# A two-layer gated attention and expert kernel: the first layer's weight pieces asked for earlier, and its end joined to the second attention in another order

## The chip, the cores and the metric

One Trainium2 chip runs the kernel on 8 of its cores. Each core computes two of the 16 batches with all of the weights, and the cores exchange nothing. A core has a matrix engine (TensorE, PE in the profile), a vector engine (VectorE, DVE), a scalar engine (ScalarE, ACT), GpSimd (POOL) and a queue engine for transfers (SyncE, SP). The metric is the device time of the slowest core, in microseconds (us).

## The reference, cut to what matters

```python
# x: 16 batches x 256 rows x 128;  ctx: 16 x 64 x 128
for l in (0, 1):
    a = l0_xattn(x, ctx) if l == 0 else l1_xattn(x, ctx)   # l0: 16 heads of 8, causal with rope on; l1: 8 heads of 64
    x = x + tanh(g_xattn[l]) * a
    f = l0_ffn(x) if l == 0 else l1_ffn(x)                 # l0: 4 experts, best 2; l1: 8 experts, best 4, and a shared one
    x = x + tanh(g_ffn[l]) * f
# l1_xattn: rows = layernorm(concat(x, ctx)); q, k, v = rows @ W; q and k divided by their length per head;
#           out = layernorm(softmax(8 q k) v @ Wo)
# expert:   (silu(u @ W1) * (u @ W3)) @ W2, weighted by the router's gate
```

The lines are an outline; what the reader needs of it is the order: attention, experts, attention, experts, with residuals between, and that the second attention needs the finished rows of layer 0 for its queries, keys and values, while the 64 context keys are known from the start.

## The kernel before, in words

A core holds its 512 rows as four tiles of 128 (tiles 0 and 1 are the first batch, 2 and 3 the second). Every product is made in three parts: an operand is split into a rounded high part and the rest as a low part, and high x high, high x low and low x high are summed in a bank. For weights ACT casts the high part (`w_hi`, L843) and POOL subtracts the low part (`w_lo`, L450); for hidden units ACT writes `h_hi` (L922) and POOL `h_lo` (L463). The orders on the five engines are written out by hand and tied by semaphores; each engine works strictly in its own order, so a waiting instruction holds all behind it.

The stages, in order:

1. **The opening** (pass A): the first attention. SP asks for the weights of layer 0's experts in eight pieces of two units (384 KB each) after everything else; ACT's queue loads `first`, `eye` and the context. ACT casts the high parts as the pieces land, between the steps of the attention, and POOL takes 10 low parts (W0_EARLY), 2 more after the rows of layer 0 are normed (W0_NEXT), 4 after the gates, then the attention weights' two pieces `wa_lo`.
2. **Layer 0's experts**: 16 units of 128 hidden columns. PE turns the normed rows (L677), makes up products (L660) and down products (L669). POOL makes `h_lo` of each unit, and of the last five units in turn with a low part for layer 1 (W1_IN_L0). After the last down product ACT copies the sum (`acc`), PE turns it (L709), DVE adds it to the rows (L1262).
3. **The way into the second attention** (pass C): the context's keys and values are multiplied (L626), dummy products follow (L538), DVE norms all four tiles (L1096), PE turns them (L800), ACT writes `kv_hi` (L956), and projections follow in the order of START. Keys and queries are copied out by ACT, squared (L972), summed per head by DVE (L1276), a nine-step reciprocal root is taken on 40 columns (L1064 to L1077; on DVE each step waits for the one before), keys are scaled (L1288), turned, and the first scores made (L761).
4. **Eight slots**, one for each batch and group of heads: scores (L761), maximum and mask on DVE (L1310), exponentials on ACT (L997), scaling on POOL (L471), turns of the weights (L776), values (L792). The scores of slot m+2 are made in slot m, the first half of them ahead of that slot's turns. The second batch's projections and turns lie in RAMP and beside slots 0 and 1.
5. **Layer 1's experts**, 24 units, in the manner of layer 0, and the last residual and store.

## Time and profile before

| | |
|---|---|
| time, median of 3 runs (lowest to highest) | 229.28 us (227.72 to 229.76) |
| the profiled execution | 228.21 us; its slowest core's span 226.4 us |
| spans of cores 0 to 7 | 225.9, 224.6, 224.2, 225.7, 222.5, 226.4, 224.9, 225.9 us |
| busy on core 5, the slowest | PE 83%, DVE 62%, ACT 57%, POOL 53% |
| opening, to the first turns of layer 0 | 30.97 us |
| layer 0, from there to the turns of its sum | 46.28 us |
| from there to the first scores of slot 0 | 20.31 us |
| from there to the turns of slot 4 | 34.61 us |

The profile is of one execution on its slowest core, core 5. Starts are counted from the span's start. An engine's busy share says little here, since each stage has its own slowest engine. What matters is which wait ends last in a stage, and so the stages are read apart, by the start of one instruction at each border.

### The profile page before, as it was taken

How to read it: one execution, taken by the hardware profiler on the slowest of the kernel's cores; microseconds unless marked ns; L12 is line 12 of the kernel's file. 1: busy time of each engine (PE TensorE's matmuls, PEld its weight loads, DVE VectorE, ACT ScalarE, POOL GpSimd, SP SyncE). 2: the span in 40 equal slices, each digit the busy share in tenths (PEclk: the TensorE clock that was granted, in tenths of full speed). 3: DMA queues.
4: the chain of work that ended last, by engine and by line, in shares of the span. 5: the costliest groups of instructions: out<-in, count | busy, mean ns of one | idle time of the engine just before them, and what ended most of it. 6: DMA issues, size and time to landing. Idle time of an engine off the chain costs nothing.

```text
span 226.4 us, 3052 instructions; the slowest of 8 cores (222.5 to 226.4 us)
## 1 busy us (share of the span) xinstructions
PE 188.0 (83%) x929; PEld 131.0 (58%) x929; DVE 141.4 (62%) x410; ACT 129.6 (57%) x277; POOL 120.5 (53%) x129
## 2 busy tenths in 40 slices
PE   0758878879998677877988899679979999999982
PEld 0527646657886433534654575446457788888851
DVE  1776547753656284947696755788577656657541
ACT  3048457966884537869669886640146554554531
POOL 0269332995579600207949998920004856565560
PEclk9995899979999999998899999999999999999996
DMA  5699999300000000000000000000000000000001
GB/s 132 117 283 322 362 310 339 147 0 3 0 0 1 0 1 0 0 0 4 0 0 3 0 0 4 0 0 0 0 3 0 0 1 4 0 0 0 0 0 46
DMA packets 4993, 11.80 MB, mean 52 GB/s; under 512 B 497, under 2 KB 2290, under 8 KB 4850
## 3 DMA queue, kind: packets, MB, share of 16 engines
q1 hardware_dynamic: 4258, 10.07, 14.5%
q0 software_dynamic: 144, 1.18, 1.5%
q10 hardware_dynamic: 576, 0.38, 0.7%
q8 instruction: 7, 0.11, 0.2%
q14 instruction: 8, 0.07, 0.1%
HBM read 11.36 MB, written 0.26 MB: 51 GB/s over the span
## 4 chain that ended last, share of the span: by engine, by line
PE 48%; DVE 18%; ACT 10%; POOL 9%; DMA 6%; issue 5%; SPq 1%; POOLq 1%; DVEq 0%; ACTq 0%
PE bank L660 18%; PE bank L669 10%; DVE sc L1310 4%; DMA w_raw<-in_w 4%; POOL h_lo L463 3%; PE bank L792 3%; PE bank L761 3%; POOL w_lo L450 3%; PE bank L776 2%; ACT sc L997 2%; DMA wA<-in_wA 2%; PE bank L724 2%; PE bank L732 2%; POOL wa_lo L450 2%; PE bank L702 1%
## 5 line engine op out<-in xcount | busy, mean ns | idle before, releaser
L463 POOL TENSOR_TENSOR h_lo<-h,h_hi 128x512 fp32r<-128x512 f32 (+1 forms) x40 | 51.3, 1290 | 47.7 <-ACT h_hi L922 47.7
L450 POOL TENSOR_TENSOR w_lo<-w_raw,w_hi 128x384 fp32r<-128x384 f32 (+1 forms) x40 | 39.2, 1001 | 12.4 <-DVE xn L1183 5.8
L1234 DVE TENSOR_TENSOR h<-act_t,bank 128x512 f32<-128x512 f32 (+1 forms) x38 | 26.0, 688 | 27.8 <-ACT act_t L913 27.8
L913 ACT ACTIVATE act_t<-bank 128x512 f32<-128x512 f32 (+1 forms) x40 | 23.7, 598 | 28.3 <-PE bank L660 28.3
L660 PE MATMUL bank<-xs_hi,w_hi 128*128 128x512 f32 (+1 forms) x80 | 32.1, 401 | 2.8 <-ACT act_t L913 2.3
L660 PE MATMUL bank<-xs_hi,w_lo 128*128 128x512 f32 (+1 forms) x80 | 31.7, 396 | 0.0
L660 PE MATMUL bank<-xs_lo,w_hi 128*128 128x512 f32 (+1 forms) x80 | 31.5, 398 | 0.0
L471 POOL TENSOR_TENSOR sc<-sc,small 128x320 f32<-128x320 f32 x32 | 22.3, 722 | 13.0 <-DVE small L1321 12.4
L1245 DVE TENSOR_TENSOR h<-h,bank 128x512 f32<-128x512 f32 (+1 forms) x38 | 25.8, 687 | 3.7 <-DVE h L1234 0.5
L922 ACT CAST h_hi<-h 128x512 fp32r<-128x512 f32 (+1 forms) x40 | 24.3, 614 | 5.7 <-DVE h L1234 3.7
L997 ACT ACTIVATE sc<-sc,small,rqb 128x320 f32<-128x320 f32 x32 | 20.6, 647 | 8.1 <-DVE small L1314 8.0
L669 PE MATMUL bank<-h_lo,w_hi 128*128 128x512 f32 (+1 forms) x40 | 16.9, 423 | 5.6 <-POOL h_lo L463 5.6
L843 ACT CAST w_hi<-w_raw 128x384 fp32r<-128x384 f32 (+1 forms) x40 | 18.7, 511 | 4.5 <-DMA w_raw<-in_w 4.4
L660 PEld LDWEIGHTS bank<-xs_hi,w_hi 128*128 128x128 f32 (+1 forms) x80 | 15.2, 190 | 7.9 <-ACT act_t L913 3.1
L1310 DVE CUSTOM_DVE_ANT_0 sc<-bank,key_row 128x320 f32<-128x320 f32 x32 | 14.4, 486 | 7.3 <-PE bank L761 7.0
L660 PEld LDWEIGHTS bank<-xs_lo,w_hi 128*128 128x128 f32 (+1 forms) x80 | 15.0, 190 | 3.3
L660 PEld LDWEIGHTS bank<-xs_hi,w_lo 128*128 128x128 f32 (+1 forms) x80 | 15.1, 188 | 3.2
L669 PE MATMUL bank<-h_hi,w_hi 128*128 128x512 f32 (+1 forms) x40 | 16.3, 406 | 0.0
L669 PE MATMUL bank<-h_hi,w_lo 128*128 128x512 f32 (+1 forms) x40 | 16.2, 404 | 0.0
L761 PE MATMUL bank<-kcT,qcT 64*128 64x320 f32 x64 | 12.9, 477 | 3.4 <-DVE small L1310 3.4
L776 PE MATMUL bank<-eye,sc 128*128 128x128 f32 (+1 forms) x96 | 13.5, 296 | 0.3 <-POOL sc L471 0.3
L669 PEld LDWEIGHTS bank<-h_lo,w_hi 128*128 128x128 f32 (+1 forms) x40 | 7.8, 195 | 9.8 <-POOL h_lo L463 8.4
(216 smaller groups left out, 320.1 us busy)
## 6 DMA issues: line engine op xcount, KB each, us to landing
w_raw<-in_w SPq DMA_DIRECT2D x7, 576.0 KB, 18.4
w_raw<-in_w SPq DMA_DIRECT2D x8, 384.0 KB, 10.4
sel<-in_sel POOLq DMA_DIRECT2D x1, 1152.0 KB, 11.2
wa_raw<-in_wa SPq DMA_DIRECT2D x2, 384.0 KB, 15.1
w_raw<-in_w SPq DMA_DIRECT2D x1, 573.0 KB, 20.0
x_res<-in_x SPq DMA_DIRECT2D x2, 128.0 KB, 3.1
wA<-in_wA SPq DMA_DIRECT2D x1, 256.0 KB, 4.3
wo<-in_wo SPq DMA_DIRECT2D x1, 256.0 KB, 14.4
```

What stands on the lines that cost most here:

```text
L450: return pool.tensor_tensor(lo[:, at:at + width], raw[:, at:at + width], hi[:, at:at + width].bitcast(F32), ALU.subtract)
L463: pool.tensor_tensor(h_lo[0:w, u % HS_BUFS, :], h32[0:w, u % H_BUFS, :], h_hi[0:w, u % HS_BUFS, :].bitcast(F32), ALU.subtract).then_inc(S. ...
L471: ins_ = pool.tensor_tensor(p, p, smalls[m % 3][:, 3, it:it + 1].to_broadcast([P, KEYS]), ALU.mult)
L660: mm = pe.matmul(to[0:w, :], wt[:, at:at + w], xt[:, :], start=(q == 0), stop=(q == 2))
L669: mm = pe.matmul(bank[Y_BANK][:, :], wt[0:w, at:at + P], ht[0:w, u % HS_BUFS, :], start=(u == 0 and q == 0), stop=(u == L.units - 1 and q ...
L761: pe.matmul(bank[half][:, 0:KEYS], qcT[part, b, g, t * P:(t + 1) * P], kcT[part, b, g, :], start=True, stop=True).then_inc(c_s, 1)
L913: act.activation(act_t[0:w, u % 2, :], bank[A_BANKS[u % 2]][0:w, :], ACT.Silu).then_inc(S.silu, 1)
L922: act.copy(h_hi[0:w, u % HS_BUFS, :], h32[0:w, u % H_BUFS, :]).then_inc(S.hi, 1)
L997: ins_ = act.activation(s_, s_, ACT.Exp, scale=rqb[:, 1, at:at + 1], bias=small[:, 1, it:it + 1], accum_out=small[:, 2, it:it + 1])
L1234: ins_ = dve.tensor_tensor(h, a, b, ALU.mult)
L1245: dve.tensor_tensor(h, h, bank[G_BANKS[p % 2]][0:w, :], ALU.mult).then_inc(S.gated, 1)
L1310: dve.tensor_tensor_reduce(sc[:, m % 3, it, :], bank[half][:, 0:KEYS], key_row[:, b, :], 1.0, NEG, ALU.add, ALU.max, small[:, 0, it:it + 1 ...
```

## The change

The text has five parts.

1. SP asks for the first two weight pieces ahead of its wait for `wqk`; ACT casts units 0 and 1 ahead of the copy of the turned queries, and 2 and 3 behind the tanh. POOL takes 12 low parts from the point at which it took 10, issues the transfer of `sel` behind the sixth, 3 low parts after the rows and 1 after the gates.
2. The products of the context's keys and values move ahead of layer 0's last two down products, into banks 0 and 3; the square, the sum and a nine-step reciprocal root of eight columns for them stand ahead of layer 0's residual on DVE. The second attention's set-up on DVE (seven instructions) moves to the start of layer 0.
3. The copy, the turns and the residual at the end of a layer go in halves, one batch each, in two banks.
4. Pass C norms, turns and projects the first batch's rows first (keys, then queries, then values); the keys are scaled straight from their banks, four heads at a time. The second batch's root is taken with the first batch's norms; its keys are projected in RAMP, its queries in slot 0, and its other steps move one or two slots on. Dummy products go from three rounds to two, and from a full one to half of one.
5. Four of layer 1's low parts (W1_IN_START) move from the slots to the start of pass C, behind the scaled context keys.

```diff
-W0_EARLY, W0_NEXT, W1_IN_L0 = 10, 2, 5
+W0_AHEAD, W0_EARLY, W0_NEXT, W1_IN_L0, W1_IN_START = 2, 12, 3, 5, 4
...
+        Y_TURNED = (X_BANK, 5)
+        C_BANKS = (A_BANKS[L0.units % 2], B_BANKS[(L0.units - 3) % 3])
...
-        START = [("p", "q", 0), ("p", "q", 1), ("p", "k", 0), ("p", "k", 1), ("tq", 0, 0), ("tq", 0, 2),
-                 ("p", "v", 0), ("p", "v", 1), ("p", "k", 2), ("p", "k", 3), ("tc", 0, 0), ("tk", 0, 0), ("tk", 0, 2)]
-        RAMP = [("p", "q", 2), ("p", "q", 3)]
-
-        BESIDE_SLOT = {0: ([], [("tq", 1, 0), ("tq", 1, 2)]),
-                       1: ([("p", "v", 2), ("p", "v", 3)], [("tk", 1, 0), ("tk", 1, 2)]),
+        START = [("p", "k", 0), ("p", "k", 1), ("p", "q", 0), ("p", "q", 1), ("tc", 0, 0), ("p", "v", 0), ("p", "v", 1),
+                 ("tq", 0, 0), ("tq", 0, 2), ("tk", 0, 0), ("tk", 0, 2)]
+        RAMP = [("p", "k", 2), ("p", "k", 3)]
+
+        BESIDE_SLOT = {0: ([], [("p", "q", 2), ("p", "q", 3)]),
+                       1: ([], [("tq", 1, 0), ("tq", 1, 2)]),
+                       2: ([("tk", 1, 0)], [("tk", 1, 2)]),
+                       3: ([("p", "v", 2), ("p", "v", 3)], []),
                        4: ([], [("o", 0, 0)])}
...
-            sp.wait_ge(wqk_loaded, 16)
-            sp.dma_start(wA[:, 4:6, :], ins["wA"][:, 4:6, :]).then_inc(wvo_loaded, 16)
-            sp.dma_start(line[:, 0:2 * P], ins["line"]).then_inc(line_loaded, 16)
-            sp.dma_start(tiles_x[:, 0], rows_x[:, 0]).then_inc(xr_loaded, 16)
-            sp.dma_start(later[:, :], ins["later"]).then_inc(later_loaded, 16)
             for n, (at, width) in enumerate(W0_PIECES):
+                if n == W0_AHEAD:
+                    sp.wait_ge(wqk_loaded, 16)
+                    sp.dma_start(wA[:, 4:6, :], ins["wA"][:, 4:6, :]).then_inc(wvo_loaded, 16)
+                    sp.dma_start(later[:, :], ins["later"]).then_inc(later_loaded, 16)
+                    sp.dma_start(line[:, 0:2 * P], ins["line"]).then_inc(line_loaded, 16)
+                if n == W0_AHEAD + 2:
+                    sp.dma_start(tiles_x[:, 0], rows_x[:, 0]).then_inc(xr_loaded, 16)
                 sp.dma_start(w0_raw[:, at:at + width], ins["w0"][:, at:at + width]).then_inc(w0_loaded[n], 16)
...
                     if L.down_slot(v) >= L.units:
+                        if L is L0 and v >= L.units - 2:
+                            c_context(v - L.units + 2)
                         down(v)
-                pe.wait_ge(S.y_read, 1)
-                for t in range(TILES):
-                    mm = pe.transpose(bank[X_BANK][:, t * P:(t + 1) * P], acc[:, t * P:(t + 1) * P], eye[:, :])
-                mm.then_inc(S.y_turned, 1)
+                for b in range(NB):
+                    pe.wait_ge(S.y_read, b + 1)
+                    for t in range(2):
+                        a = b * NT + t * P
+                        mm = pe.transpose(bank[Y_TURNED[b]][:, t * P:(t + 1) * P], acc[:, a:a + P], eye[:, :])
+                    mm.then_inc(S.y_turned, 1)
...
+            def turn_rows(b):
+
+                pe.wait_ge(c_xn, b + 1)
+                if b == 1:
+                    pe.wait_ge(c_tq, 2)
...
                 c_scores(0, 0)
+                turn_rows(1)
                 c_scores(0, 1)
-                for t in range(2):
-                    c_work(RAMP[t])
-                    c_scores(1, t)
+                c_scores(1, 0)
+                c_work(RAMP[0])
+                c_scores(1, 1)
+                c_work(RAMP[1])
...
             ffn(L0, w0_hi, w0_lo, lambda u: pe.wait_ge(w0_lo_made, u + 1))
-            c_context()
-            keep_clock_up(3)
+            keep_clock_up(2, to=1)
             pass_c()
...
+                if L is L0:
+                    dve.wait_ge(c_csq, 1)
+                    c_sum(0, sq[:, 1, :])
+                    dve.wait_ge(c_ss, 1)
+                    rsqrt(ss[:, 0, :], H1, least=1e-24, buf=rqb, at=0)
+                    dve.engine_nop().then_inc(c_rq, 1)
...
+                rsqrt(ss[:, n0:n1, :].rearrange("p j h -> p (j h)"), (n1 - n0) * H1, least=1e-24, buf=rqb, at=n0 * H1,
+                      extra=2 if b == 0 else 0)
                 dve.engine_nop().then_inc(c_rq, 1)
-                dve.wait_ge(c_qk, QK_TILES.index(("p", "k", 2 * b + 1)) + 1)
+                if b == 0:
+                    for h0 in (0, H1 // 2):
+                        for t in range(2):
+                            ins_ = scaled(k32[:, t, :], bank_of(("p", "k", t))[:, :], sum_at("k", t), h0, h0 + H1 // 2)
+                        ins_.then_inc(c_kn, 1)
+                    for t in (2, 3):
+                        ins_ = dve.tensor_scalar(xn[:, t, :], tile(t), mv[:, t, 0:1], rqb[:, 1, e0 + t - 2:e0 + t - 1],
+                                                 ALU.subtract, ALU.mult)
+                    ins_.then_inc(c_xn, 1)
+                    return
```

The order of the instructions on POOL in the opening, before (f0_rows and f0_gates stand for layer 0's normed rows and gates):

```order
L499 DMA sel<-in_sel 128x2304 [waits a_q]
L450 TENSOR_TENSOR w_lo<-w_raw,w_hi 128x384 [waits w0_hi_made] x5
L503 TENSOR_TENSOR ctx_lo<-ctx,ctx_hi 128x128 [waits c_ctx_hi]
L450 TENSOR_TENSOR w_lo<-w_raw,w_hi 128x384 [waits w0_hi_made] x5
L450 TENSOR_TENSOR w_lo<-w_raw,w_hi 128x384 [waits w0_hi_made,f0_rows]
L450 TENSOR_TENSOR w_lo<-w_raw,w_hi 128x384 [waits w0_hi_made]
L450 TENSOR_TENSOR w_lo<-w_raw,w_hi 128x384 [waits w0_hi_made,f0_gates]
L450 TENSOR_TENSOR w_lo<-w_raw,w_hi 128x384 [waits w0_hi_made] x3
L450 TENSOR_TENSOR wa_lo<-wa_raw,wa_hi 128x768 [waits wa_hi_made] x2
L463 TENSOR_TENSOR h_lo<-h,h_hi 128x512 [waits f0_hi] x4
```

and now:

```order
L460 TENSOR_TENSOR w_lo<-w_raw,w_hi 128x384 [waits w0_hi_made,a_q]
L460 TENSOR_TENSOR w_lo<-w_raw,w_hi 128x384 [waits w0_hi_made] x5
L511 DMA sel<-in_sel 128x2304
L513 TENSOR_TENSOR ctx_lo<-ctx,ctx_hi 128x128 [waits c_ctx_hi]
L460 TENSOR_TENSOR w_lo<-w_raw,w_hi 128x384 [waits w0_hi_made] x6
L460 TENSOR_TENSOR w_lo<-w_raw,w_hi 128x384 [waits w0_hi_made,f0_rows]
L460 TENSOR_TENSOR w_lo<-w_raw,w_hi 128x384 [waits w0_hi_made] x2
L460 TENSOR_TENSOR w_lo<-w_raw,w_hi 128x384 [waits w0_hi_made,f0_gates]
L460 TENSOR_TENSOR wa_lo<-wa_raw,wa_hi 128x768 [waits wa_hi_made] x2
L473 TENSOR_TENSOR h_lo<-h,h_hi 128x512 [waits f0_hi] x4
```

Two low parts more stand ahead of the rows, one more directly behind them, and three fewer between the gates and `wa_lo`, behind which the first `h_lo` stands.

The order on DVE at the start of layer 0, where before the subtraction `xs_lo` followed the two `xn` rows at once:

```order
L1241 TENSOR_SCALAR xn<-x_res,mv,rs 128x128 x2
L1335 MEMSET key_row 128x256
L1336 TENSOR_SCALAR key_row<-later 128x64
L1335 MEMSET key_row 128x256
L1336 TENSOR_SCALAR key_row<-later 128x64
L1338 TENSOR_SCALAR lno<-later,tg 128x128 x2
L1339 TENSOR_SCALAR qks<-first 128x1
L1310 TENSOR_TENSOR xs_lo<-bank,xs_hi 128x512 [waits f0_x_hi,dve_own]
```

Seven set-up instructions have come between the rows and `xs_lo`.

The order on ACT from slot 0's second exponentials to slot 2's first turns, before (L997 are exponentials, `pcT` copies of turned weights, `qcT` and `kcT` turned queries and keys):

```order
L997 ACTIVATE sc,small<-sc,small,rqb 128x320 [waits c_bias]
L997 ACTIVATE sc,small<-sc,small,rqb 128x320
L979 COPY qcT<-bank 128x512 [waits c_qk_turned] x2
L997 ACTIVATE sc,small<-sc,small,rqb 128x320 [waits c_bias]
L997 ACTIVATE sc,small<-sc,small,rqb 128x320
L1018 COPY ocT<-bank 128x256 [waits c_pv]
L966 COPY v<-bank 128x512 [waits c_projected] x2
L1007 COPY pcT<-bank 128x512 [waits c_p_turned]
L1013 COPY pcT<-bank 64x512 [waits c_p_turned]
L997 ACTIVATE sc,small<-sc,small,rqb 128x320 [waits c_bias]
L997 ACTIVATE sc,small<-sc,small,rqb 128x320
L987 ACTIVATE kcT<-bank,qks 128x2x256 [waits c_qk_turned] x2
```

and now:

```order
L1052 ACTIVATE sc,small<-sc,small,rqb 128x320 [waits c_bias]
L1052 ACTIVATE sc,small<-sc,small,rqb 128x320
L1025 COPY q<-bank 128x512 [waits c_projected]
L1014 ACTIVATE sq<-bank 128x512 [waits c_sums,c_projected]
L1025 COPY q<-bank 128x512 [waits c_projected]
L1014 ACTIVATE sq<-bank 128x512 [waits c_sums,c_projected]
L1052 ACTIVATE sc,small<-sc,small,rqb 128x320 [waits c_bias]
L1052 ACTIVATE sc,small<-sc,small,rqb 128x320
L1073 COPY ocT<-bank 128x256 [waits c_pv]
L1062 COPY pcT<-bank 128x512 [waits c_p_turned]
L1068 COPY pcT<-bank 64x512 [waits c_p_turned]
L1052 ACTIVATE sc,small<-sc,small,rqb 128x320 [waits c_bias]
```

Slot 0 now has copies and squares of two query tiles where it had two copies of turned queries; these have moved to slot 1, in place of the values and the turned keys.

## Rows read from the trace of the kernel before

**Rows 1.** Page, head: the span of the slowest core.

```profile
span 226.4 us, 3052 instructions; the slowest of 8 cores (222.5 to 226.4 us)
```

**Rows 2.** Chain of waits, opening: start us, us, what.

```profile
8.28 8.21 DMA w_raw<-in_w
```

**Rows 3.** Timeline, first turns of layer 0: core 4, then core 5.

```profile
28.94 0.63 PE L677 MATMUL bank<-eye,xn 128*128 128x128 f32 x4 [1.05 <-ACT xn L894]
30.97 0.63 PE L677 MATMUL bank<-eye,xn 128*128 128x128 f32 x4 [1.04 <-ACT xn L894]
```

**Rows 4.** Windows: stretch, busy PE, PEld, DVE, ACT, POOL, clock, DMA share, GB/s.

```profile
20.00:30.00 10.00, 9.13 (x68) 6.21 (x66) 6.79 (x26) 4.95 (x13) 4.58 (x5) 0.79 1.00 335
```

**Rows 5.** Timeline, core 5, start of layer 0: start, us, what [idle before].

```profile
32.25 0.69 DVE L1250 TENSOR_TENSOR xs_lo<-bank,xs_hi 128x512 fp32r<-128x512 f32 x1 [1.93 <-ACT xs_hi L925]
37.94 3.96 POOL L450 TENSOR_TENSOR w_lo<-w_raw,w_hi 128x384 fp32r<-128x384 f32 x4 [5.59 <-DVE g L1220]
42.95 2.30 ACT L922 CAST h_hi<-h 128x512 fp32r<-128x512 f32 x4
46.77 0.50 PE L669 MATMUL bank<-h_lo,w_hi 128*128 128x512 f32 x1 [2.25 <-POOL h_lo L463]
```

**Rows 6.** Timeline, core 5, beside POOL: steps of a two-column rsqrt on DVE.

```profile
145.66 2.90 POOL L450 TENSOR_TENSOR w_lo<-w_raw,w_hi 128x384 fp32r<-128x384 f32 x3
145.69 0.98 DVE L1064 TENSOR_SCALAR rs<-c_mv 128x2 f32<-128x2 f32 x1
148.60 0.16 DVE L1071 TENSOR_TENSOR rs<-rs 128x2 f32<-128x2 f32 x1
```

**Rows 7.** Windows, columns as in rows 4: core 5, then core 4.

```profile
48.00:51.40 3.40, 3.40 (x9) 2.64 (x8) 1.47 (x3) 2.35 (x6) 3.40 (x3) 0.51 0.00 0
45.80:49.20 3.40, 3.40 (x16) 2.74 (x15) 1.65 (x3) 2.98 (x7) 3.40 (x4) 1.00 0.00 0
```

**Rows 8.** Timeline, core 4: turns of layer 0's sum.

```profile
73.75 0.66 PE L709 MATMUL bank<-eye,acc 128*128 128x128 f32 x4 [0.68 <-ACT acc L951]
```

**Rows 9.** Timeline, core 5: end of layer 0.

```profile
74.76 1.27 POOL L463 TENSOR_TENSOR h_lo<-h,h_hi 128x512 fp32r<-128x512 f32 x1
76.08 0.49 PE L669 MATMUL bank<-h_lo,w_hi 128*128 128x512 f32 x1 [1.23 <-POOL h_lo L463]
77.25 0.66 PE L709 MATMUL bank<-eye,acc 128*128 128x128 f32 x4 [0.68 <-ACT acc L951]
```

**Rows 10.** Timeline, core 5: from the residual to the first scores.

```profile
77.94 0.76 DVE L1262 TENSOR_TENSOR x_res<-bank,x_res 128x256 f32<-128x256 f32 x2 [4.77 <-PE bank L709]
81.84 1.11 DVE L1096 TENSOR_SCALAR xn<-x_res,mv,rs 128x128 f32<-128x128 f32 x4
83.71 0.78 ACT L956 ACTIVATE kv_hi<-bank,first 128x512 fp32r<-128x512 f32 x1 [3.50 <-PE bank L800]
90.77 0.69 DVE L1276 TENSOR_REDUCE ss<-sq 128x8 f32<-128x512 f32 x1 [0.30 <-ACT sq L972]
93.58 2.14 DVE L1288 TENSOR_TENSOR k<-k,rqb 128x512 f32<-128x512 f32 x2
97.56 0.81 PE L761 MATMUL bank<-kcT,qcT 64*128 64x320 f32 x4
```

**Rows 11.** Timeline, core 5: slots 0 to 4.

```profile
106.16 2.82 PE L776 MATMUL bank<-eye,sc 128*128 128x128 f32 x12 [0.33 <-POOL sc L471]
110.93 0.49 DVE L1310 CUSTOM_DVE_ANT_0 sc<-bank,key_row 128x320 f32<-128x320 f32 x1 [1.61 <-PE bank L761]
114.75 1.53 PE L776 MATMUL bank<-eye,sc 128*128 128x128 f32 x12
132.17 1.53 PE L776 MATMUL bank<-eye,sc 128*128 128x128 f32 x12
```

**Rows 12.** Lines, core 5, 97.5 to 132.2: count, busy us, mean ns, idle before.

```profile
L972 ACT ACTIVATE sq<-bank 128x512 f32<-128x512 f32 x2 | 1.2, 593 | 0.0
L997 ACT ACTIVATE sc<-sc,small,rqb 128x320 f32<-128x320 f32 x24 | 15.5, 647 | 5.8 <-DVE small L1314 5.8
```

More of the change, by code:

```diff
@@ L390, in build @@
         PROJECTED = [w for w in WORK if w[0] == "p"]
+        KEPT = [w for w in QK_TILES if w[1] == "q" or w in REST]
         def read_of(w):
@@ L517, in _ @@
                     w1_lo_part(u - L0.units + W1_IN_L0)
-            rest = list(range(W1_IN_L0, L1.units))
+            rest = list(range(W1_IN_L0 + W1_IN_START, L1.units))
             pool.wait_ge(c_rq, 1)
+            pool.wait_ge(c_kc, 1)
+            pool.wait_ge(c_lo, 1)
             keys = kc32[:, :].rearrange("p (h c) -> p h c", h=H1)
@@ L523, in _ @@
                 .then_inc(c_kcn, 1)
+            for u in range(W1_IN_L0, W1_IN_L0 + W1_IN_START):
+                if u == W1_IN_L0 + 2:
+                    pool.wait_ge(c_rq, 2)
+                w1_lo_part(u)
             for m in range(SLOTS):
@@ L863, in pass_a @@
                 ins_.then_inc(a_ctxdup, 1)
+                hi_early = 2 * W0_AHEAD
+                for u in range(W0_UNITS):
+                    w0_hi_part(u)
                 act.wait_ge(a_t, 1)
@@ L868, in pass_a @@
                 act.activation(tg[:, :], row("g"), ACT.Tanh).then_inc(gate_ready, 1)
-                hi_early = 5
-                for u in range(hi_early):
+                for u in range(W0_UNITS, hi_early):
                     w0_hi_part(u)
@@ L947, in ffn, with c_context_in, c_inputs, c_square @@
                 if L is L0:
+                    act.wait_ge(c_kvc, 1)
+                    act.activation(sq[:, 1, :], bank[C_BANKS[0]][:, :], ACT.Square).then_inc(c_csq, 1)
                     act.activation(warm[:, :], tg[:, 0:1], ACT.Exp)
                 act.wait_ge(S.down, L.units)
-                act.copy(acc[:, :], bank[Y_BANK][:, :]).then_inc(S.y_read, 1)
-            def c_inputs():
-                act.wait_ge(c_t, 1)
-                for to, done in ((kv_hi, c_hi), (lat32, c_lat32)):
-                    act.activation(to[:, :], bank[7][:, :], ACT.Identity, scale=col("ln_l_w"),
-                                   bias=col("ln_l_b")).then_inc(done, 1)
+                for b in range(NB):
+                    part = slice(b * NT, (b + 1) * NT)
+                    act.copy(acc[:, part], bank[Y_BANK][:, part]).then_inc(S.y_read, 1)
+            def c_context_in():
+                act.copy(kc32[:, :], bank[C_BANKS[0]][:, :]).then_inc(c_kc, 1)
+                act.wait_ge(c_kvc, 2)
+                act.copy(vc32[:, :], bank[C_BANKS[1]][:, :]).then_inc(c_vc, 1)
+            def c_inputs(b):
+                act.wait_ge(c_t, b + 1)
+                act.activation(kv_hi[:, b * NT:(b + 1) * NT], bank[N_BANKS[b]][:, 0:NT], ACT.Identity,
+                               scale=col("ln_l_w"), bias=col("ln_l_b")).then_inc(c_hi, 1)
+            def c_square(w):
+                n = QK_TILES.index(w)
+                act.wait_ge(c_proj, PROJECTED.index(w) + 1)
+                if n >= 1:
+                    act.wait_ge(c_ss, n)
+                act.activation(sq[:, n % 2, :], bank_of(w)[:, :], ACT.Square).then_inc(c_sq, 1)
             def c_work(w):
@@ L1358, in pass_c @@
             def pass_c():
-                dve.wait_ge(S_OF[L0.name].x, NB)
-                row_stats(range(TILES))
-                rows_in(slice(0, TILES), 1.0 + LN_EPS, LN_EPS * LN_EPS).then_inc(c_xn, 1)
-                dve.wait_ge(c_csq, 1)
-                c_sum(0, sq[:, 1, :])
-                c_setup_all()
-                dve.wait_ge(c_lat32, 1)
-                dve.tensor_tensor(kv_lo[:, :], lat32[:, :], kv_hi[:, :].bitcast(F32), ALU.subtract).then_inc(c_lo, 1)
+                residual(L0, 0)
+                dve.wait_ge(S_OF[L0.name].x, 1)
+                row_stats((0, 1))
+                rows_in(slice(0, 2), 1.0 + LN_EPS, LN_EPS * LN_EPS).then_inc(c_xn, 1)
+                residual(L0, 1)
+                c_low(0)
+                dve.wait_ge(S_OF[L0.name].x, 2)
+                row_stats((2, 3))
                 for w in START[:4]:
@@ L1411, in _ @@
             ffn(L1)
+            for b in range(NB):
+                residual(L1, b)
 PER_CORE = ("x", "ctx_1024", "mask_BxS2_bf0", "mask_BxS2_bk0")
```

160 lines of the change are left out of this document (97 added, 63 removed).

## The prediction, made before the changed kernel had run

> **What bounds the kernel now.** I read the page first for the span [rows 1], then the chain of waits, then the timeline of the slowest core, core 5, stage by stage at the borders that front sets; the windows served for the clock and for core 4, which runs the same program and differs only in when its transfers landed. Each stage has its own bound.
>
> In the opening the chain sits for 8.21 us on the first weight piece [rows 2]: ACT's casts stand in its order between the steps of the attention, so the attention waits for the piece. Core 4, whose pieces came early, turned layer 0's rows at 28.94 and core 5 at 30.97 [rows 3]. From 20 to 30 us the transfer engines are busy all the time, at 335 GB/s [rows 4]: no transfer is made earlier without another being made later. In layer 0's start PE waits 2.25 us for the first `h_lo` at 46.77, behind four low parts that POOL began only at 37.94 and two `wa_lo` [rows 5]. PE's clock then falls to its lower level, 1.2 GHz, for one stretch on core 5 (0.51) and not on core 4 (1.00) [rows 7]. Layer 0's last part goes by POOL: the last third product waits 1.23 us for its `h_lo` [rows 9]. The way into the second attention is a chain over DVE, PE and ACT in which nearly nothing overlaps [rows 10]. In the slots PE's orders wait on copies and maxima [rows 11, 12].
>
> **The change part by part.** All in us, on core 5.
>
> *Opening, 30.97 to 29.5: -1.5.* With the first two pieces asked for directly behind `wA`, core 5 should come to what core 4 shows, 28.94. Against that, 768 KB ahead of the small transfers of ACT's queue take 768 KB / 335 GB/s = 2.3 if they delay those in full, and 0 if not; I take 0.6, nearer to nothing because ACT issues its four transfers as its first instructions, and SP the pieces behind two others. Ends: -2.0 and +0.3. The row shows only that the engines as a whole are full. The Trainium skill, page "DMA: Bandwidth & Descriptors", section "Queues, rings and completion order", says that each transfer engine takes turns between the queues with work, a packet at a time; by it pieces and small transfers would share rather than stand in line, and the delay would be near the full 2.3. No row before shows both queues loaded at that moment.
>
> *Layer 0 to its first third product, 15.80 (46.77 - 30.97) to 14.83: -0.97.* Three low parts leave POOL's stretch behind the gates: 3 x 0.99 = 2.97 of 3.96 [rows 5]. The first `h_lo` needs `h_hi` too: ACT casts four from 42.95 in 2.30, so the first ends at 43.53, and an `h_lo` takes 1.27 [rows 9], to 44.8 where now it ends at 46.72. So -1.92, not -2.97: `h_hi` is late next. What gives back: seven set-up instructions now stand ahead of `xs_lo`, and beside them POOL's three parts. Beside a busy POOL a step of two columns took 0.98 on DVE, without it 0.16 [rows 6]. DVE sits idle 1.93 ahead of `xs_lo` [rows 5], so the set-up is free unless it is stretched; if each of three held steps takes one `w_lo`, 2.97 + 0.3 - 1.93 = 1.3. Ends 0 and +1.3; I take +0.95, nearer the held end, since rows 6 show just these neighbours. Everything behind `xs_lo` moves with it.
>
> *To the turns of layer 0's sum: -1.7.* From the first turns to those of the sum core 5 takes 46.28 (77.25 - 30.97), core 4 44.81 (73.75 - 28.94) [rows 3, 8, 9]. The difference, 1.47, is the stretch at 1.2 GHz, which came behind the 2.25 wait. That wait now shrinks to a few tenths, so I take -1.5 (ends 0, and -1.5). The halved copy of the sum gives 0.2 of the 0.68 that PE waits for it [rows 9]. The six context products go into PE's waits for `h_lo`, 1.23 each for the last units [rows 9], and cost nothing; without those waits they would cost six times 3.40 / 16 = 0.21 [rows 7], 1.3.
>
> *Turns to first scores, 20.31 (97.56 - 77.25) to 15.65: -4.66.* Before, by rows 9 and 10: the residual ends at 78.70 (1.45), rows normed 82.95 (4.25), `kv_hi` ends 84.49 (1.54), the fourth sum 91.46 (6.97), the root 93.58 (2.12), scores 97.56 (3.98). After:
> - Residual 1.87. The moved root is one sum of 0.69 and nine steps of 0.16 to 0.2, but two of them meet the last `h_lo` and a `w1_lo` on POOL and take about 1 each [rows 6]; begun near 75.0, it ends near 78.5, where the half turns are there at 77.5, so the residual ends some 0.4 later than now.
> - Two tiles normed instead of four: half of 1.11, and as much off the statistics: 4.25 - 1.0 = 3.25.
> - Turns and `kv_hi` in half size: 1.05.
> - Four squares without copies between: 1.45 until the first keys stand, a square of 0.59 [rows 12], four sums of 0.69: 4.8.
> - The root of 34 columns 2.3, with a step for the second batch's rows.
> - Four heads of two tiles, half of 2.14, then turns and copy: 2.35.
>
> *First scores to the turns of slot 4, 34.61 (132.17 - 97.56) to 39.55: +4.95.* What the stage before gains was work, and part of it now lies here. Turns begin 8.60 behind the first scores in slot 0 and 8.59 later in slot 1 [rows 11], 6.82 and 5.58 later in the next two. I laid the new orders out by hand: +0.35 to slot 0 for the second batch's turns and low part; +0.2 to slot 1. To slot 2 +3.6 (10.4): the query sums of slot 0 wait for ACT, where two copies and two squares (4 x 0.59) stand behind exponentials of 2 x 0.65 [rows 12], and with them the maximum that stood at 110.93 [rows 11] is 2.6 later; the second norms (2.12 as in rows 10, and one held step of rows 6, some 0.8 more) and scaled keys (1.3, between half of 2.14 and all of it) stand ahead of the next maximum; and the scores of slot 4 stand ahead of slot 2's turns, behind exponentials (2 x 0.65), an `ocT` copy and a key copy (half a 0.65 and a whole one): 2.3. To slot 3 +1.1, with v2 and v3, and to slot 4 -0.4. Ends: 0 (all of it finds idle places) and the slower rival below. Four fewer low parts in the slots, on POOL, gain nothing there: POOL was waiting.
>
> *Layer 1 and the end: -0.8.* The last copy, turns and residual in halves, as the 0.68 wait and 0.66 turns of rows 9 show them, and twice, since half of the residual also gets out earlier. Ends 0 and -1.0.
>
> Sum: -1.5 - 0.97 - 1.7 - 4.66 + 4.95 - 0.8 = -4.7. The profiled execution took 228.21 with a span of 226.4, 1.07 under the median of 229.28. The span would be 221.7, that execution 223.5, and the median **224.6**. A measurement can tell about 1%, so faster is below 227.0 and slower above 231.6.
>
> **The rivals.**
> - *The slots give back less.* If ACT's copies find idle places, the slots lose 2.2 and not 4.95, and if the set-up is not held, 1.0 less: 224.6 - 2.75 - 1.0 = 220.9. For it: ACT is busy for 57% of the span and DVE for 62%. Against it: the new copies stand just where the next scores wait. Chance 0.22.
> - *The opening is not shortened,* so that the change does not do what its first part says: the small transfers lose what the pieces win. Then +1.5: 226.1, and 227.6 if also the stretch at 1.2 GHz stays. The page's rule of queues taking turns would make it so. For it: the transfer engines are full [rows 4]; against it: at 8 us, when the pieces would start, core 5 only waits [rows 2]. Chance 0.12.
> - *PE's clock falls in the transition.* There are fewer dummy products, and the context's products no longer stand in that stretch. In 3.40 us core 5 made 9 products and core 4 made 16 [rows 7], 0.38 against 0.21 each; 24 projection products at 0.17 more are +4.1, and 228.7. For it: the clock fell after a wait of 2.25 on core 5 [rows 5, 7]. Chance 0.10.
> - *Slower: each early slot waits on its own copies.* If the next scores, which stand ahead of the turns, wait in every one of slots 0 to 3 for ACT's copies as I see it for one, each takes 10.4: 8.95 + 4 x 10.4 = 50.6 in place of 39.55, +11, 235.6. It decides from the point at which a slot's maxima come later than the turns of the slot before. Against it: in slots 0, 2 and 3 the copies are not ahead of the scores that stand first. Chance 0.08.
>
> **How the numbers follow.** My forecast has 0.48 and itself runs from 222.5 to 226.8, by the ends of the opening, of the held set-up and of the clock's stretch. Faster: nearly all of it, the first rival, and three quarters of the second, 0.76; within 1%: the rest of that and the clock, 0.16; slower: the last rival, 0.08. The range 219.5 to 229.0 holds the forecast, most of the first rival, the second, and the low end of the third, about 0.8.
>
> **What the profile would show.** Right, step by step: the first turns of layer 0 at 29 to 30 on core 5; the third product of the first down waiting under 1; no stretch near 0.5 behind it; first scores about 15.7 behind the turns of the sum; slot 4's turns about 39.5 behind the first scores, with the longest step, over 10, between slots 1 and 2. The forecast is wrong if the clock of the transition reads near 0.5, if `first` or the eye land later than 2 us behind their time now, if the set-up on DVE takes under 1.5 in all, or if the slots' steps come out alike.

## The result: 1.6% slower, where 2% faster was forecast

The changed kernel takes 232.00 us in the median of 4 runs (231.23 to 232.28), the kernel before 228.63 beside it (227.72 to 229.76): a ratio of 1.0156, with a 95% interval of 1.0118 to 1.0194. In some executions of any of these kernels the cores of one die show a lower granted clock and take some per cent longer, and all times below leave such executions out. The head of its page, and the row of PE's granted clock in 40 slices of the span (tenths of full speed):

```profile
span 230.2 us, 3079 instructions; the slowest of 8 cores (226.9 to 230.2 us)
...
PEclk9998599999999979967887999999999999999996
```

The slowest core is now core 4, which was the fastest before. The clock is down in slice 15, in the way into the second attention, and in slices 18 to 22, the first slots; slices 4 and 5 lie in the opening. The timeline of core 5, the core of the prediction's rows (start, us, what):

```profile
31.73 0.63 PE L693 MATMUL bank<-eye,xn 128*128 128x128 f32 x4 [1.05 <-ACT xn L943]
...
46.88 0.50 PE L685 MATMUL bank<-h_lo,w_hi 128*128 128x512 f32 x1 [0.47 <-POOL h_lo L473]
...
75.66 0.71 PE L729 MATMUL bank<-eye,acc 128*128 128x128 f32 x4 [0.46 <-ACT acc L997]
...
91.67 1.44 PE L789 MATMUL bank<-kcT,qcT 64*128 64x320 f32 x4
...
133.59 0.66 PE L806 MATMUL bank<-eye,sc 128*128 128x128 f32 x4
```

And of core 4, at the same places without the second:

```profile
33.05 0.63 PE L693 MATMUL bank<-eye,xn 128*128 128x128 f32 x4 [1.04 <-ACT xn L943]
...
76.96 0.71 PE L729 MATMUL bank<-eye,acc 128*128 128x128 f32 x4 [0.46 <-ACT acc L997]
...
93.65 0.81 PE L789 MATMUL bank<-kcT,qcT 64*128 64x320 f32 x4 [0.20 <-ACT kcT L1042]
...
136.50 1.53 PE L806 MATMUL bank<-eye,sc 128*128 128x128 f32 x12
```

Each stage is the difference of two of these starts, as it was in rows 3, 5 and 8 to 11:

| stage, us | before, core 5 | forecast | after, core 5 | after, core 4 |
|---|---|---|---|---|
| opening | 30.97 | 29.5 | 31.73 | 33.05 |
| layer 0 to its first third product | 15.80 | 14.83 | 15.15 | 15.12 |
| from there to the turns of its sum | 30.48 | 28.78 | 28.78 | 28.79 |
| turns to first scores | 20.31 | 15.65 | 16.01 | 16.69 |
| first scores to slot 4's turns | 34.61 | 39.55 | 41.92 | 42.85 |
| the rest of the span | 94.2 | 93.4 | 93.4 | 93.7 |

On core 5 the span rose by 0.6 where -4.7 was forecast. Of the miss of 5.3, the opening is 2.2 and the slots 2.4; the other four stages are 0.4 us off at most. Core 4 lost another 1.3 in the opening, 0.7 on the way to the scores and 0.9 in the slots.

**The opening.** The chain of waits on core 4 (start, us, what) no longer sits on a weight piece:

```profile
2.23 9.44 DMA eye<-in_eye
11.67 0.06 issue
11.72 0.30 POOL eye_r L499
12.02 0.14 issue
12.16 1.20 PE bank L569 x4
```

The eye (an identity matrix, 64 KB) takes 9.44 us to land. The first products with the masks (L569) read a copy of it, and everything behind them is work on the path. On core 5 the chain sits in the same way on `first`, the transfer asked for just before the eye on the same queue:

```profile
1.74 7.36 DMA first<-in_first
```

Rows 2 showed the weight piece in that place.

### The profile page after: what moved, and what is told of

Same layout as the page of the kernel before. It is cut to its first block, busy times and chain, and to the rows that moved or that the text cites. A ratio compares the mean times of both kernels' runs of the same rounds, so it can differ in the third digit from the quotient of the medians.

```text
span 230.2 us, 3079 instructions; the slowest of 8 cores (226.9 to 230.2 us)
## 1 busy us (share of the span) xinstructions
PE 190.0 (83%) x929; PEld 133.9 (58%) x929; DVE 146.8 (64%) x425; ACT 127.8 (56%) x277; POOL 120.6 (52%) x129
## 4 chain that ended last, share of the span: by engine, by line
PE 56%; DVE 21%; ACT 10%; issue 6%; DMA 4%; POOL 1%; ACTq 1%; POOLq 1%; DVEq 0%
PE bank L676 21%; PE bank L685 10%; PE bank L789 4%; DMA eye<-in_eye 4%; PE bank L806 4%; PE bank L824 4%; DVE sc L1405 3%; PE bank L751 2%; ACT sc L1052 2%; PE bank L760 2%; PE bank L718 2%; DVE ss L1356 1%; PE bank L628 1%; ACT sq L1014 1%; ACT act_t L955 1%
## 5 line engine op out<-in xcount | busy, mean ns | idle before, releaser
L1052 ACT ACTIVATE sc<-sc,small,rqb 128x320 f32<-128x320 f32 x32 | 20.7, 647 | 7.1 <-DVE small L1409 6.9
L789 PE MATMUL bank<-kcT,qcT 64*128 64x320 f32 x64 | 14.2, 520 | 6.4 <-DVE small L1405 4.4
L685 PE MATMUL bank<-h_hi,w_hi 128*128 128x512 f32 (+1 forms) x40 | 15.8, 394 | 0.0
L685 PE MATMUL bank<-h_hi,w_lo 128*128 128x512 f32 (+1 forms) x40 | 15.7, 394 | 0.0
L806 PE MATMUL bank<-eye,sc 128*128 128x128 f32 (+1 forms) x96 | 15.7, 328 | 0.0
L806 PEld LDWEIGHTS bank<-eye,sc 128*128 128x128 f32 (+1 forms) x96 | 13.0, 163 | 4.2 <-issue 3.4
```

The source lines that it names most:

```text
L685: mm = pe.matmul(bank[Y_BANK][:, :], wt[0:w, at:at + P], ht[0:w, u % HS_BUFS, :], start=(u == 0 and q == 0), stop=(u == L.units - 1 and q ...
L789: pe.matmul(bank[half][:, 0:KEYS], qcT[part, b, g, t * P:(t + 1) * P], kcT[part, b, g, :], start=True, stop=True).then_inc(c_s, 1)
L806: mm = pe.transpose(bank[PT_BANKS[kt]][0:r, to:to + P], sc[:, m % 3, it, at:at + r], eye[:, :])
L1052: ins_ = act.activation(s_, s_, ACT.Exp, scale=rqb[:, 1, at:at + 1], bias=small[:, 1, it:it + 1], accum_out=small[:, 2, it:it + 1])
```

## The experiments

All times are medians beside runs of the kernel before on the same chip; that kernel's own median moved from 228.6 to 230.1 between them, so ratios are the better reading. The changed kernel's ratio, for comparison, is 1.0156.

**1 and 2. The two halves of the change apart.** The kernel before with the first part alone, and the changed kernel without it. The first part is the order of transfers, casts and low parts:

```diff
-W0_EARLY, W0_NEXT, W1_IN_L0 = 10, 2, 5
+W0_AHEAD, W0_EARLY, W0_NEXT, W1_IN_L0 = 2, 12, 3, 5
...
             for n, (at, width) in enumerate(W0_PIECES):
+                if n == W0_AHEAD:
+                    sp.wait_ge(wqk_loaded, 16)
...
-                hi_early = 5
-                for u in range(hi_early):
+                for u in range(W0_UNITS, hi_early):
```

> The kernel before with the change's first part alone (two weight pieces ahead, the casts and the low parts that go with them). Theory: the eye lands about 5 us late behind the two pieces, so the first turns of layer 0 come at about 32 on every core instead of 28.9 to 32.1; layer 0 wins back 0.5 at its start and the 1.1 to 1.5 of the stretch at the lower clock; the sum is 0 to +1 us, so 228.6 to 229.6, and nothing behind layer 0 moves. Rival (the first part does what I forecast and all the loss lies behind layer 0): first turns at 29.5, 224 to 226 us.

> The changed kernel with the first part taken back (order of transfers, casts and low parts as before), everything from the moved context products on kept. Theory: opening as before (first turns at 28.9 to 32.1, the eye landing near 6.6), turns of layer 0's sum to first scores 16 to 16.7, first scores to layer 1's first turns 70.7 to 73.4, which is 7 to 9 more than before: 230 to 232 us, so this half is slower by itself. Rival (the slots are longer only because of what the opening did to later orders): slots within 5 of before, 226 to 228 us.

The first part alone took 228.02, ratio 0.9950 (0.9922 to 0.9977): 0.5% faster. Its opening is later by about as much as the changed kernel's, 30.7 to 33.9 over the cores. But layer 0 to its first third product took 14.0 on every core, 1.8 less than before and near the -1.92 of the prediction. On core 5:

```profile
32.50 0.63 PE L679 MATMUL bank<-eye,xn 128*128 128x128 f32 x4 [1.05 <-ACT xn L898]
46.54 0.50 PE L671 MATMUL bank<-h_lo,w_hi 128*128 128x512 f32 x1 [0.47 <-POOL h_lo L465]
```

The rest of layer 0 took 28.94 to 29.25. Without the first part the time was 231.81, ratio 1.0143 (1.0077 to 1.0208), and its slots (first scores to layer 1's first turns) took 70.7 to 73.4, before 63.7 to 64.1. On core 5 of that run:

```profile
95.11 1.44 PE L787 MATMUL bank<-kcT,qcT 64*128 64x320 f32 x4
...
166.50 0.66 PE L691 MATMUL bank<-eye,xn 128*128 128x128 f32 x4 [0.17 <-DVE xn L1150]
```

So the new way through the attention is slower by itself, and the rival that the slots suffer from the opening falls.

**3. The early pieces behind the eye.** In the changed kernel ACT issues the first two pieces itself, behind its four small transfers, and SP leaves them out:

```diff
+                if n >= W0_AHEAD:
+                    sp.dma_start(w0_raw[:, at:at + width], ins["w0"][:, at:at + width]).then_inc(w0_loaded[n], 16)
...
                 act.dma_start(eye[:, :], ins["eye"]).then_inc(eye_loaded, 16)
+                for n, (at, width) in enumerate(W0_PIECES[:W0_AHEAD]):
+                    act.dma_start(w0_raw[:, at:at + width], ins["w0"][:, at:at + width]).then_inc(w0_loaded[n], 16)
```

> The changed kernel, but the two early pieces are issued on ACT's queue behind the eye, not on SP's. Theory (two queues share the transfer engines by turns, one queue goes in its order): the eye lands within 5 us of its issue as before, the first turns of layer 0 come at 28.5 to 29.5 on every core, 3 us earlier than in the changed kernel, 228.5 to 229.5 us in all. Rival (the engines are full, and 768 KB ahead of anything cost 2.3 us whatever the queue): eye late or the next transfers late, first turns at 31 or later, within 1 us of the changed kernel's 232.0.

It took 229.41, ratio 1.0014 (0.9983 to 1.0046). The transfer issues on core 4 (KB, us from issue to landing), first in the kernel before:

```profile
eye<-in_eye ACTq DMA_DIRECT2D x1, 64.0 KB, 4.4
```

in the changed kernel:

```profile
eye<-in_eye ACTq DMA_DIRECT2D x1, 64.0 KB, 9.4
```

and with the pieces behind the eye:

```profile
eye<-in_eye ACTq DMA_DIRECT2D x1, 64.0 KB, 5.7
```

The timeline of that run on core 4:

```profile
30.11 0.63 PE L694 MATMUL bank<-eye,xn 128*128 128x128 f32 x4 [1.04 <-ACT xn L946]
```

The same bytes on the same engines: from another queue they delay the eye by 5.0 us, behind it in its own queue by 1.3. The first turns came at 29.2 to 30.5 over the cores, up to 1 later than expected; the gain was 2.6 by the medians, 3.3 by the ratios, where some 3 was expected. The Trainium skill, page "DMA: Bandwidth & Descriptors", section "Queues, rings and completion order", has each transfer engine take turns between the queues with work; this pair of runs agrees with it, though no view here shows the turns themselves.

**4 and 7. Dummy products in the slots' waits.** Ten, then five shorter ones:

```diff
                 turn_rows(1)
+                keep_clock_up(1, parts=1, to=2)
                 c_scores(0, 1)
+                keep_clock_up(1, to=2)
                 c_scores(1, 0)
+                keep_clock_up(1, parts=1, to=2)
                 c_work(RAMP[0])
...
+                    if m in (1, 2):
+                        keep_clock_up(1, to=2)
                     if m + AHEAD < SLOTS:
```

The run with ten had one of half size, two, one, and twice three of full size at the same places; the five are two of a quarter of the size and three of full size.

> The changed kernel with ten dummy products of PE in the waits ahead of the first scores' second half, slot 1's and slot 2's next scores (1 to 1.4 us each, into a bank that stands free there). Theory (the slots lose their 2 to 4 us beyond the forecast to PE's clock, which falls to 0.5 behind these waits): granted clock of the first 30 us of the slots above 0.9, first scores to layer 1's first turns 68 to 69 instead of 70.7 to 73.4, 228.5 to 230 us. Rival (the chain of ACT's copies, sums and maxima sets the slots and PE's clock does not matter): clock higher, but the time within 1 us of 232.0, or longer by what the dummies delay.

> The changed kernel with five dummy products of PE, 0.24 to 0.95 us each and each shorter than the wait it stands in (the ten of the run before took 2.84 in slots 1 and 2, more than the waits of 1.8 and 1.64 there). Theory (the clock is worth 1 to 2 us in the slots if the dummies delay nothing): slot 0's turns at 10 behind the first scores, steps to slots 1 and 2 as in the changed kernel or shorter, clock above 0.9, 230 to 231 us. Rival (the chain over ACT and DVE sets the slots): clock above 0.9 and the time within 0.7 of the changed kernel's 232.0.

Ten took 233.24, ratio 1.0180 (1.0126 to 1.0234): a miss, and not clear of the changed kernel. The timeline of PE on core 4, first in the changed kernel, then with the ten, says why:

```profile
112.41 0.81 PE L789 MATMUL bank<-kcT,qcT 64*128 64x320 f32 x4 [1.80 <-DVE small L1405]
...
106.86 2.84 PE L554 MATMUL bank<-wo,eye 128*128 128x512 f32 x6
109.64 0.81 PE L789 MATMUL bank<-kcT,qcT 64*128 64x320 f32 x4
```

Three dummies fill 2.84 us, the wait that they stand in was 1.80 long, and the scores behind them start late: this core's clock read 1.00 up to slot 4, yet slot 4's turns came 41.8 behind the first scores. Five took 231.69, ratio 1.0112 (1.0080 to 1.0143): 0.3 better than the changed kernel by the medians, which is the rival's side, and 1.0 by the ratios. Its cores differ, though: spans of 224.3 to 229.9 in one execution. On core 0, with the full clock, slot 4's turns begin 39.9 behind the first scores; on core 7, whose clock read 0.53 in the first 3 us of the slots and 0.62 in 3 us of slot 2, 41.2. The wrong conclusion would be that the clock is worth nothing: what is measured is the slowest of eight cores, and on one of them it falls anyway.

**5. The mended opening in the kernel before.** Run 1, with the pieces behind the eye.

> The kernel before with the change's first part alone, the two early pieces issued on ACT's queue behind the eye. Theory (the first part was right but for the eye; everything that loses more lies in the new way into and through the second attention): first turns of layer 0 near 30.0 on every core, its start 14.0, its rest 29.0, and everything behind as before: 228.0 of the run with the pieces on SP, less 2.6, so 225.4, between 224.5 and 226.5. Rival (the gain of 2.6 between the changed kernel and its run with the pieces behind the eye came from elsewhere): 227.5 to 228.5.

225.56, ratio 0.9836 (0.9789 to 0.9883), first turns at 29.0 to 30.6, the slots at 63.7 as before: the theory's 225.4 within 0.2. One part was not as before: from layer 0's sum to the first scores it took 20.3 to 21.7 (20.3 to 20.7 before), with a granted clock of 1.00 on the fastest core there and 0.86 on the slowest. This is the fastest version of all, 1.6% under the kernel before and some 3% under the changed one.

**6. The queries ahead of slot 0.**

```diff
-        RAMP = [("p", "k", 2), ("p", "k", 3)]
+        RAMP = [("p", "k", 2), ("p", "k", 3), ("p", "q", 2), ("p", "q", 3)]
...
-        BESIDE_SLOT = {0: ([], [("p", "q", 2), ("p", "q", 3)]),
+        BESIDE_SLOT = {0: ([], []),
```

> The changed kernel, but the second batch's queries are projected, copied, squared and summed right behind its keys, ahead of slot 0, where the change has them in slot 0. Theory (slot 0's query sums wait for ACT's copies and squares behind exponentials, and DVE's second maximum of slot 0's scores, the second norms and the scaled keys wait for the sums, so that slots 1 and 2 come late): the next maximum of slot 0 and the norms come 2.5 us earlier against slot 0's turns, slot 0's turns come up to 1.5 later, the steps to slots 1 and 2 are together 3 to 4.5 shorter than 18.9, and the whole is 1.5 to 3 shorter: 229 to 230.5. Rival (PE's clock makes the slots long, not this chain): steps as in the changed kernel, 231.5 to 233.5.

234.37, ratio 1.0228 (1.0196 to 1.0260): a miss. On core 0 the turns of slots 0, 1 and 2 began 13.1, 19.9 and 32.8 behind the first scores, in the changed kernel 11.0, 20.2 and 30.0. Slot 1's step fell by 2.4, as the theory has it, and slots 0 and 2 gave that back and more: the second norms no longer waited for sums, but they stood as before ahead of the next maximum on DVE and began 19.2 behind the first scores, where the changed kernel has 18.8; and PE's clock read 0.50 over the first 9 us of the slots. The step moved; the work on the chain did not become less.

**8. The keys' root early.** The second root in two halves, the keys' in slot 0 where DVE waited, the queries' at the end of slot 1:

```diff
                         c_p_in(m)
+                    if m == 0:
+                        c_norms_of("k")
...
-                    if m == 0:
-                        c_norms(1)
+                    if m == 0:
+                        c_keys_scaled()
+                    if m == 1:
+                        c_norms_of("q")
```

> The changed kernel with the second batch's reciprocal root in two halves: the keys' right behind slot 0's copy on DVE, where DVE waits 2.1 us for the squares of the queries, the scaled keys behind the last maximum of slot 0's scores, the queries' root at the end of slot 1. Nothing of the work is dropped; one root more is taken. Theory (DVE's ten root steps and two scaled keys, 4.3 to 5 us, stand in one piece ahead of slot 1's first maximum, and the scores behind it wait): that maximum comes 2.5 to 3 us earlier behind slot 0's turns, the steps to slots 1 and 2 together 16 to 17 instead of 18.9, first scores to layer 1 about 69, 229.5 to 230.5 us. Rival (ACT's copies set the step, or PE's clock): 231.5 to 232.5.

231.88, ratio 1.0107 (1.0021 to 1.0193): by the median the rival's number, by the ratios 1.1 better than the changed kernel, with an interval that holds the changed kernel's 1.0156 too. DVE and PE on core 4:

```profile
106.52 0.93 DVE L1125 TENSOR_SCALAR rqb<-rqb 128x16 int32<-128x16 int32 x1
107.48 0.93 DVE L1128 TENSOR_TENSOR rqb<-rqb 128x16 f32<-128x16 f32 x1
...
111.99 1.80 DVE L1369 TENSOR_TENSOR k<-k,rqb 128x512 f32<-128x512 f32 x2
```

```profile
111.95 1.23 PE L789 MATMUL bank<-kcT,qcT 64*128 64x320 f32 x4 [2.55 <-DVE small L1418]
113.11 2.73 PE L806 MATMUL bank<-eye,sc 128*128 128x128 f32 x12
```

Two steps of the early root met POOL's low parts and took 0.93 instead of 0.18, the sums of the queries came behind them, and the scores of slot 3 waited 2.55 us for the maximum that followed (1.80 in the changed kernel). Slots 1 and 2 together came to 18.8 to 19.8 on all cores, where 16 to 17 were expected. The place I had found idle was idle only until something stood in it.

**9. The set-up later.** The seven steps on DVE at layer 0's thirteenth unit.

```diff
-                if L is L0:
-                    c_setup_all()
                 dve.wait_ge(S.x_hi, 1)
...
+                    if L is L0 and u == L.units - 4:
+                        c_setup_all()
```

> The changed kernel with the seven set-up steps on DVE moved from the start of layer 0 to its thirteenth unit. Theory (beside POOL's three low parts they hold back the low part of the rows): first turns of layer 0 to the first down's third product 14.0 instead of 15.1 to 15.4, the rest of layer 0 as it was, 230.7 to 231 us. Rival (that start is set by POOL's orders alone): 15.1 or more, 232.0.

233.45, ratio 1.0187 (1.0081 to 1.0293): a miss in the time. Layer 0's start took 14.0 on every core, as expected; but the rest of layer 0 took 30.4 in place of 28.8. The set-up on DVE, core 4:

```profile
65.24 1.51 DVE L1338 TENSOR_SCALAR lno<-later,tg 128x128 f32<-128x128 f32 x2
```

and POOL behind it:

```profile
69.22 1.29 POOL L473 TENSOR_TENSOR h_lo<-h,h_hi 128x512 fp32r<-128x512 f32 x1 [1.59 <-ACT h_hi L964]
```

There it held up the hidden unit, and POOL, which bounds that part, waited 1.59 for it. The price of the set-up at the start, 1.1, was right; its new place costs 1.6.

**10 and 11. The mends together.** Ten: runs 3, 7, 8 and 9 in one. Eleven: runs 3 and 7, and four dummies in place of two between layer 0 and the rows.

> The changed kernel with the four mends together: early pieces behind the eye, set-up later, five short dummies, the keys' root early. Theory (the four causes add up): 232.0 - 2.6 - 1.1 - 0.3 to 1.2 - 1.5 to 2.5 = 224.6 to 226.5, about what the kernel before reaches with the mended opening alone (225.6), so that the new way into the second attention pays nothing by itself even then. Rival (the causes hide one another): 227 or more.

> The changed kernel with the early pieces behind the eye, the five short dummies in the slots, and four dummy products in place of two ahead of the second batch of steps (between layer 0 and the first turned rows), where the clock of the changed kernel read 0.60 to 0.84; all other parts of the change kept. Theory (the forecast failed by two terms, the late eye and the clock of the transition and the slots; its orders by hand were right): first turns 29.2 to 30.5, turns of layer 0's sum to first scores 15.3 to 15.8 without a low stretch, slot 4's turns 39.9 behind the first scores on cores at the full clock, spans near 222 there and 224 to 226 where a stretch stays low, 225.5 to 227 us. Rival (something else, unnamed, is still in the miss): 228 or more.

Ten took 226.83, ratio 0.9899 (0.9813 to 0.9985), 0.3 above its range, whose sum had counted the later set-up at -1.1, where run 9 has +0.5. Eleven took 229.28, ratio 0.9996 (0.9954 to 1.0039), no clear gain over run 3, with spans of 222.1 to 227.5 us in the profiled execution: by the time the rival's side, by the cores both. Core 2 kept the full clock from the transition to the end of the slots, and its first scores and slot 4's turns are

```profile
88.86 0.81 PE L790 MATMUL bank<-kcT,qcT 64*128 64x320 f32 x4 [0.20 <-ACT kcT L1050]
...
128.74 1.53 PE L807 MATMUL bank<-eye,sc 128*128 128x128 f32 x12
```

which is 39.88; its span was 222.2. Core 4 of the same execution:

```profile
90.04 1.12 PE L790 MATMUL bank<-kcT,qcT 64*128 64x320 f32 x4 [0.21 <-ACT kcT L1050]
...
132.84 1.53 PE L807 MATMUL bank<-eye,sc 128*128 128x128 f32 x12
```

42.80. Of the 2.9 between them, slot 0 has 0.9 and slot 2 has 2.0. The windows (busy PE, PEld, DVE, ACT, POOL, granted clock, DMA share, GB/s), core 2 first, from 22 to 34 us behind its first scores:

```profile
110.86:116.86 6.00, 4.03 (x24) 1.93 (x25) 3.38 (x13) 4.46 (x12) 5.36 (x8) 1.00 0.00 0
116.86:122.86 6.00, 6.00 (x41) 3.87 (x42) 3.47 (x12) 4.39 (x12) 3.81 (x5) 1.00 0.01 3
```

and core 4, its first 3 us of the slots and the same distance as core 2:

```profile
90.04:93.04 3.00, 3.00 (x12) 1.66 (x12) 1.13 (x6) 2.22 (x6) 0.00 (x0) 0.56 0.00 0
112.00:118.00 6.00, 3.95 (x17) 1.63 (x18) 4.24 (x16) 3.64 (x11) 4.70 (x6) 0.69 0.00 0
118.00:124.00 6.00, 6.00 (x30) 3.65 (x30) 1.74 (x7) 2.47 (x5) 3.30 (x4) 0.74 0.00 0
```

One program, one execution: the core with the stretches at 0.69 and 0.74 made 47 products in those 12 us, the other 65. Core 2's clock read 1.00 over all of its slots up to slot 4.

## Why the prediction was wrong, step by step

**The opening, the step that failed first.** Its term was -1.5, with the delay of the small transfers put at 0.6 out of 0 to 2.3 and the reason that ACT's transfers are issued first. Issue was first, landing was not: the eye came 5.0 us later on core 4 and 3.8 on core 5, more than the 2.3 that I called the far end, and the stage took +0.8 on core 5 and +4.1 on core 4. An eye over 2 us late was the prediction's own sign of being wrong. Against the rival "the opening is not shortened" I had set that the pieces would start at 8 us, when core 5 only waits. They started at 1.75, with ACT's small transfers under way (issues in the changed kernel, core 4):

```profile
1.75 0.90 SPq L442 DMA_DIRECT2D w_raw<-in_w  x2
2.23 0.45 ACTq L904 DMA_DIRECT2D eye<-in_eye  x1
```

The engines were full or nearly full there too, and at less than 335 GB/s. Core 4 of the kernel before, then of the changed one (columns as in rows 4):

```profile
2.00:4.00 2.00, 0.00 (x0) 0.00 (x0) 0.21 (x2) 1.28 (x2) 0.00 (x0) 1.00 1.06 276
...
4.00:6.00 2.00, 1.20 (x4) 0.93 (x4) 1.53 (x9) 0.59 (x3) 0.00 (x0) 1.00 0.87 168
6.00:8.00 2.00, 0.00 (x0) 0.00 (x0) 1.58 (x9) 0.00 (x0) 0.00 (x0) 1.00 0.88 204
```

The 2.3 priced 768 KB at the rate of 20 to 30 us; at the 168 and 204 GB/s of these rows they are some 4.2 us, an estimate. That the bytes hurt by standing on another queue is what run 3 shows: behind the eye they cost it 1.3. The rival, with 0.12, named the mechanism and sized it at +1.5 against the forecast; core 4 paid 3.6 against it (33.05 to 29.5). Run 3 gives 2.6 of the total time back.

**Layer 0.** The first `h_lo` was rightly put behind `h_hi`: without the set-up that stage took 14.03 (runs 1, 5 and 9), 1.77 under before, where I had 1.92. With the set-up it took 15.15; I had taken 0.95 out of 0 to 1.3, and it was 1.1. The timeline of DVE on core 5 shows the hold, beside POOL's three low parts from 31.15 to 34.09:

```profile
31.26 0.97 DVE L1336 TENSOR_SCALAR key_row<-later 128x64 f32<-128x64 uint8 x2
...
32.12 2.04 DVE L1338 TENSOR_SCALAR lno<-later,tg 128x128 f32<-128x128 f32 x2
...
34.32 0.69 DVE L1310 TENSOR_TENSOR xs_lo<-bank,xs_hi 128x512 fp32r<-128x512 f32 x1
```

In the kernel before, with POOL idle beside it, the same step on the same core:

```profile
84.11 0.47 DVE L1270 TENSOR_SCALAR lno<-later,tg 128x128 f32<-128x128 f32 x2
```

The rest of layer 0 was right to the hundredth, 28.78 on core 5: the wait ahead of the third product fell from 2.25 to 0.47 [rows 5], and the stretch at 1.2 GHz [rows 7] was gone. In the kernel before, and in run 2 with its wait of 2.25 kept, this part took 30.3 to 30.5 on twelve of the sixteen cores and 28.8 to 29.0 on the other four; with the short wait no core of the changed kernel took over 28.81.

**Turns to first scores.** 15.65 forecast (the terms as written add up to 15.62), 16.01 and 16.69 measured, and 15.53 to 15.57 on the five cores of run 11 that kept the full clock there. The terms held; the rival "PE's clock falls in the transition" was half right: in the changed kernel the clock of this stretch read under 1.00 on every core, 0.90 on six (1.1 longer than in run 11), 0.93 on core 5 (0.5) and 0.96 on core 3 (0.2). The kernel before already read 0.92 there on five cores, at 20.5 to 20.7; core 5, the one I had read, was not among them.

**The slots, the second step that failed.** The steps as the prediction lists them put the turns 8.95, 17.74, 28.16, 34.84 and 39.46 behind the first scores (their sum is +4.85, not the +4.95 of the forecast). On the cores that kept the full clock, in runs 7 and 11, they came at 9.0, 18.1, 28.6, 35.2 and 39.9. Part of this fit is luck. The base was core 5 of the kernel before, whose clock was down in slot 1; first that step on core 5, then on core 4:

```profile
106.16:114.75 8.59, 8.59 (x47) 5.95 (x47) 6.23 (x20) 6.51 (x19) 7.89 (x10) 0.81 0.00 0
...
102.67:109.87 7.20, 7.07 (x47) 4.59 (x47) 6.54 (x18) 6.71 (x19) 7.20 (x10) 1.00 0.00 0
```

Full clock against full clock (run 11's core 2 against core 4 before), slot 1 costs 2.0 more where I had 0.2, slot 2 costs 2.7 where I had 3.6, and all five steps 5.6. These rows were also the warning: in the kernel before, slot 1 was already 1.4 longer where the clock was down, on the very core that I read.

In the changed kernel itself slot 4's turns came 1.4 to 4.0 later still over the cores, and its windows on core 4 show with what:

```profile
93.65:99.65 6.00, 3.71 (x17) 1.65 (x17) 4.09 (x18) 4.33 (x11) 2.06 (x3) 1.00 0.01 3
99.65:105.65 6.00, 5.67 (x18) 3.20 (x18) 3.50 (x13) 4.87 (x13) 2.47 (x4) 0.50 0.00 1
...
111.65:117.65 6.00, 4.81 (x24) 4.02 (x24) 5.62 (x22) 2.81 (x7) 2.15 (x4) 0.72 0.00 0
```

In the first 6 us of the slots PE was busy for 3.71, waiting for maxima; then the clock read 0.50. I had counted the waits that the new orders make, and not what PE's clock does behind them. The clock rival had its place in the transition and its price, +4.1, worked out from 24 products there; what came was 1.4 to 4.0 us in the slots, and run 7's dummies take it away on the cores where they hold the clock up. The slower rival (each early slot waits 10.4) did not come: steps on core 5 were 9.2, 9.9 and 6.6. Nor did the first rival, slots that give back only 2.2.

So the sign was wrong because even at the full clock a gain of 4.8 in the transition (20.30 to 15.54) is paid for with 5.6 in the slots (34.2 to 39.9), where I had 4.66 and 4.95, and the opening and PE's clock, which should have carried the rest or cost nothing, went the other way. The last term, -0.8 for layer 1 and the end, came as forecast. Run 2 shows the attention's half alone at +1.4%, run 5 the opening's half, mended, at -1.6%.

**What stays open.** Why PE's clock falls on one core and not on another with the same program; which part of the work moved into the slots costs the 5.6 (runs 6 and 8 move pieces of it and win no clear time, and the four low parts of the fifth point were not run apart); and whether another order of the slots keeps the transition's gain. Run 10's slots, with short dummies and the split root, took 69.1 on four cores and up to 71.0 on others, still over 5 more than before.
